# A two-adapter residual kernel whose first loads are dealt to other queues: ids on ScalarE's, three of A0's eight on SyncE's, ten warm-up products for thirteen

## The chip, the core and the metric

The kernel runs on one core of a Trainium2 chip. The metric is the device time of one execution in microseconds, the median of several runs; lower is better. Five engines work side by side: TensorE (PE) for products, VectorE (DVE), ScalarE (ACT) and GpSimd (POOL) for elementwise work, and SyncE (SP), which only issues transfers. ACT and POOL issue transfers too. Each engine works through its own queue in the order written, and engines wait for one another by semaphores.

## The reference

Eight sequences of 512 rows and 2048 features. Each picks by number a rank-16 adapter of a first set (8 pairs) and one of a second set (16 pairs):

```python
# x: (8, 512, 2048); A0: (8, 2048, 16); B0: (8, 16, 2048); W: (2048, 2048); A1: (16, 2048, 16); B1: (16, 16, 2048)
x = x + einsum('bnr,bor->bno', einsum('bni,bri->bnr', x, B0[ids0]), A0[ids0])
x = x + x @ W + einsum('bsr,bro->bso', einsum('bsi,bir->bsr', x, A1[ids1]), B1[ids1])
```

All is float32, and both scalings are 1.

## The kernel before

The identity is added to the diagonal tiles of W, so that the residual `x + x @ W` becomes one product. Every float32 operand is split in two parts of a shorter format, `hi` (a cast, on ScalarE) and `lo` (operand less `hi`, on VectorE), and a product is the three products hi·hi, lo·hi and hi·lo, added up in PSUM. The large product runs by Strassen's scheme: seven products of half-size blocks (one level of it in `one_level` for the first four sequences, two levels later in the program for the other four). A product has eight units; a unit is one tile of W (128 x 1024, double-buffered as `w_hi`, `w_lo`) against one piece of x.

Only the start is touched, in `one_level`. In the listing:

- `gpsimd` builds `eye`, waits for the numbers (`ids_loaded`), and then, one number after the other, reads it with `value_load` and issues one load of 128 KB: eight of A0 (into `a0_raw`, a part of buffer `u3`, which the trace calls `u`), then B0's and A1's rows for the first sequence (`load_in`, into `in_raw`, semaphore `in_loaded`), then eight of A1.
- `sync` loads the numbers, unit 0's W tile in two halves (`w_raw[0]`), unit 1's W and x, then waits for `w_hi_done` 2 and loads unit 2's, waits for `in_loaded` and loads unit 3's, and then A21, the block from which a sum with A11 is formed (`load_a21`).
- `scalar` loads x's first piece in two halves, casts them to `b_hi`, and W's halves to `w_hi[0]`. Later in its queue stand, in this order, the casts of unit 1, two of A0 (`a0_split`), the input adapters (`in_split`), x and W of unit 2, and so on.
- `vector` adds the identity to W's halves (`eye_half`), forms `b_lo` (`x_half`) and `w_lo` (`w_half`), and then the same for later units. At unit 1 it also subtracts in A21 (`w_second`), ahead of the residuals of unit 3.
- `tensor` begins with `wake`, products of `eye` with itself whose result is not used. Then `first_units` (unit 0's and unit 1's tiles), unit 0's products with A0 (`p_mm`, line 1347), and the products with the input adapters (`in_mm`, line 1305), then unit 2 (line 1412) and the rest.

Semaphores with small counts order the start: `w_half_loaded`, `x_half_loaded`, `hi_half`, `lo_half`.

Of the kernel before, what the change touches and what calls it, by code (L numbers as in the profile page):

```python
# [22 lines left out]
ALU = mybir.AluOpType  # L23

P = 128
# [69 lines left out]
def one_level(nc, ctx, own, shared, xT, A0n, B0, W, A1, B1, yT):  # L95

    NB = shared.ids.shape[2]
    NA0, _, C, R = A0n.shape
# [5 lines left out]
    PAIRS = NB // 4  # L104
    LAST = PAIRS * PRODUCTS * UNITS
    BANKS, RAWS, STAGES = 5, 4, 4

    X_HALF, W_HALF = 1, 2
    EYE_HALF, X_LO_HALF, W_LO_HALF = 1, 2, 3

    def at(n):
        return n // (PRODUCTS * UNITS), n // UNITS % PRODUCTS, n % UNITS
# [143 lines left out]
    for n in range(unit(1, P1, 0), LAST):  # L256
# [13 lines left out]
        _, _, i, region = best  # L270
# [11 lines left out]
    def sem(name):  # L282
        return ctx.enter_context(nc.semaphore(name))
# [43 lines left out]
    ids_loaded = shared.ids_loaded  # L327
# [19 lines left out]
    g_stored = sem("g_stored")  # L347

    eye_done = shared.eye_done
    w_half_loaded = sem("w_half_loaded")  # L350
    x_half_loaded = sem("x_half_loaded")
    hi_half = sem("hi_half")
    lo_half = sem("lo_half")
# [131 lines left out]
    def gpsimd(pool, early):  # L485
# [72 lines left out]
            pool.dma_start(y_at(2 * p + 1, m), u2[:, m, :]).then_inc(u2_stored[m // 4], 16)  # L558

        pool.wait_ge(ids_loaded, 16)  # L560
        for b in range(NB):
            pool.dma_start(a0_raw[:, b, :, :], A0n[bass.ds(id0(b), 1), :, :, :].rearrange("a p c r -> (a p) c r")
                           ).then_inc(a0_loaded, 16)
        load_in(0)
# [47 lines left out]
    def sync(sp, early):  # L612
# [138 lines left out]
            sp.dma_start(w_ops[FIRST_OF[o], k, :, 2 * e:2 * e + 2, :], w_tile(n)[:, :, :]  # L751
                           ).then_inc(job_stored[place_of[n]], 16)

        sp.dma_start(ids[:, :, :], shared.ids_in).then_inc(ids_loaded, 16)

        for c, w_sem in ((0, w_half_loaded), (1, w_loaded[0])):
            sp.dma_start(w_raw[0][:, c:c + 1, :], unit_of(W[A11], 0)[:, c:c + 1, :]).then_inc(w_sem, 16)
        for u in range(1, 4):
            if u == 2:
                sp.wait_ge(w_hi_done, 2)  # L760
            if u == 3:
                sp.wait_ge(in_loaded, 32)
            load_raw(u)
            load_x(0, X11, u)
# [60 lines left out]
    def scalar(act, early):  # L825
# [28 lines left out]
        def a0_split(a, j):  # L854
            kh = a % 2
            if a:
                act.wait_ge(*unit_end(P_PRODUCTS[a - 1] * UNITS + 4 + j))
            act.wait_ge(a0_late_loaded if a == 3 else a0_loaded, 16 * NB)
            src = a0_late[:, :, 2 * j:2 * j + 2, :] if a == 3 else \
                a0_raw[:, :, kh * HC + 2 * j:kh * HC + 2 * j + 2, :]  # L860
            act.copy(a0_hi[:, 2 * j:2 * j + 2, :].rearrange("p c (b r) -> p c b r", b=NB),
                     src.rearrange("p b c r -> p c b r")).then_inc(a0_hi_done, 1)
# [57 lines left out]
        def fix(q):  # L920
# [5 lines left out]
            act.wait_ge(fix_mm_done, q + 1)  # L926
            act.copy(stage[s % STAGES][:, :], (j_ps, p_ps)[q % 2][:, :]).then_inc(fix_done, 1)

        for c, x_sem in ((0, x_half_loaded), (1, x_loaded[X11][0])):
            act.dma_start(x_raw[X11][:, c:c + 1, :], xT[0, 0, :, 0, c:c + 1, :]).then_inc(x_sem, 16)  # L930
        act.wait_ge(x_half_loaded, 16)
        act.copy(b_hi[:, 0, :], x_raw[X11][:, 0, :]).then_inc(hi_half, 1)
        act.wait_ge(lo_half, EYE_HALF)
        act.copy(w_hi[0][:, 0, :], w_raw[0][:, 0, :]).then_inc(hi_half, 1)
        act.wait_ge(x_loaded[X11][0], 16)
        act.copy(b_hi[:, 1, :], x_raw[X11][:, 1, :]).then_inc(x_hi_done, 1)
        act.wait_ge(presum_done, 1)
# [47 lines left out]
    def vector(dve, early):  # L985
        def w_add(n):

            p, o, u = at(n)
            raw = w_tile(n)
            dve.wait_ge(*w_came(n))  # L990
            use = keep_use(n)
            if two_blocks(p, o):
                if use is None:
                    dve.wait_ge(s2_loaded[u % 3], 16 * (u // 3 + 1))
                else:
                    dve.wait_ge(x_loaded[X21][use % 4], 16 * (use // 4 + 2))
                last = dve.tensor_tensor(raw[:, :, :], w_raw[n % RAWS][:, :, :], raw[:, :, :],
                                         ALU.subtract if o == P3 else ALU.add)
                if n not in begun:
                    last.then_inc(presum_done, 1)  # L1000
                    return
                last.then_inc(sum_begun, 1)
                dve.wait_ge(sum_begun, begun.index(n) + 1)
            for c in range(2):
                col = (2 * (u % 4) + c - 4 * (u // 4)) * P
                last = dve.tensor_tensor(raw[:, c, col:col + P], raw[:, c, col:col + P], eye[:, :], ALU.add)
            last.then_inc(presum_done, 1)
# [175 lines left out]
                dve.tensor_tensor(b, b, d, ALU.subtract).then_inc(job_summed, 1)  # L1183

        def eye_half(c):
            dve.wait_ge(*((w_loaded[0], 16) if c else (w_half_loaded, 16)))
            dve.tensor_tensor(w_raw[0][:, c, c * P:(c + 1) * P], w_raw[0][:, c, c * P:(c + 1) * P], eye[:, :],
                              ALU.add).then_inc(presum_done if c else lo_half, 1)

        def w_half(c):  # L1190
            dve.wait_ge(*((w_hi_done, 1) if c else (hi_half, W_HALF)))
            dve.tensor_tensor(w_lo[0][:, c, :], w_raw[0][:, c, :], w_hi[0][:, c, :].bitcast(F32), ALU.subtract
                              ).then_inc(w_ready if c else lo_half, 1)

        def x_half(c):
            dve.wait_ge(*((x_hi_done, 1) if c else (hi_half, X_HALF)))
            dve.tensor_tensor(b_lo[:, c, :], x_raw[X11][:, c, :], b_hi[:, c, :].bitcast(F32), ALU.subtract
                              ).then_inc(x_ready if c else lo_half, 1)

# [94 lines left out]
    def tensor(pe):  # L1294
# [64 lines left out]
        def first_units():  # L1359

            for c in range(2):
                for w, x in ((w_hi, b_hi), (w_hi, b_lo), (w_lo, b_hi)):
                    if x is b_lo:
                        pe.wait_ge(*((x_ready, 1) if c else (lo_half, X_LO_HALF)))
                    elif w is w_lo:
                        pe.wait_ge(*((w_ready, 1) if c else (lo_half, W_LO_HALF)))
                    elif c:
                        pe.wait_ge(w_hi_done, 1)
                        pe.wait_ge(x_hi_done, 1)
                    else:  # L1370
                        pe.wait_ge(hi_half, W_HALF)
                    for t in range(4):
                        pe.matmul(y_ps[t][:, :], w[0][:, c, t * P:(t + 1) * P], x[:, c, :],  # L1373
                                  start=(c == 0 and w is w_hi and x is b_hi), stop=False)
            pe.wait_ge(w_hi_done, 2)
            pe.wait_ge(x_hi_done, 2)
            for w, x in ((w_hi, b_hi), (w_lo, b_hi), (w_hi, b_lo)):
                if w is w_lo:
                    pe.wait_ge(w_ready, 2)
                if x is b_lo:  # L1380
                    pe.wait_ge(x_ready, 2)
                for t in range(4):
                    for c in range(2):
                        pe.matmul(y_ps[t][:, :], w[1][:, c, t * P:(t + 1) * P], x[:, 2 + c, :], start=False, stop=False)  # L1384

        def wake():

            pe.wait_ge(eye_done, 2)
            for _ in range(13):
                pe.matmul(j_ps[:, 0:P], eye[:, :], eye[:, :], start=True, stop=True)  # L1390

        wake()
# [1336 lines left out]
```

## Time and profile before

| | |
|---|---|
| median of 3 runs | 1297.2 us (1296.56 to 1297.44) |
| the profiled execution, its own time | 1297.05 us |
| its span, first to last instruction | 1294.9 us |
| TensorE busy | 1288.5 us |
| VectorE busy | 951.2 us |
| ScalarE busy | 459.1 us |
| GpSimd busy | 161.5 us |
| HBM read and written over the span | 244 GB/s |

All durations of the text come from this one profiled execution. Its span is 2.15 us shorter than its time; the difference lies around the span. Times of rows are counted from the first instruction. A matmul's end is modelled in the profile, so TensorE's pace is read from starts, not from ends.

### The profile page before, as it was taken

How to read it: one execution, taken by the hardware profiler on the slowest of the kernel's cores; microseconds unless marked ns; L12 is line 12 of the kernel's file. 1: busy time of each engine (PE TensorE's matmuls, PEld its weight loads, DVE VectorE, ACT ScalarE, POOL GpSimd, SP SyncE). 2: the span in 40 equal slices, each digit the busy share in tenths (PEclk: the TensorE clock that was granted, in tenths of full speed). 3: DMA queues.
4: the chain of work that ended last, by engine and by line, in shares of the span. 5: the costliest groups of instructions: out<-in, count | busy, mean ns of one | idle time of the engine just before them, and what ended most of it. 6: DMA issues, size and time to landing. Idle time of an engine off the chain costs nothing.

```text
span 1294.9 us, 15454 instructions
## 1 busy us (share of the span) xinstructions
PE 1288.5 (100%) x5694; PEld 1067.1 (82%) x5694; DVE 951.2 (73%) x1024; ACT 459.1 (35%) x542; POOL 161.5 (12%) x277
## 2 busy tenths in 40 slices
PE   9999999999999999999999999999999999999998
PEld 8888888888888888888888888888888888888887
DVE  4547757456784686877677866769898897778998
ACT  3422222223234422332232444333443345444451
POOL 3001120111033210001201200111100110100011
PEclk9999999999999999999999999999999999999999
DMA  7886877669999965668978573582965987867457
GB/s 276 302 292 210 300 248 236 232 216 316 361 368 223 290 230 192 211 229 290 368 238 312 188 264 106 194 273 108 257 239 195 361 262 220 238 164 249 132 180 194
DMA packets 86988, 316.05 MB, mean 244 GB/s; under 512 B 14898, under 2 KB 14898, under 8 KB 80514
## 3 DMA queue, kind: packets, MB, share of 16 engines
q1 hardware_dynamic: 61010, 245.92, 54.4%
q0 software_dynamic: 25616, 68.63, 18.9%
q8 instruction: 46, 0.75, 0.2%
q10 hardware_dynamic: 288, 0.52, 0.1%
q14 instruction: 28, 0.23, 0.0%
HBM read 212.96 MB, written 103.09 MB: 244 GB/s over the span
## 4 chain that ended last, share of the span: by engine, by line
PE 97%; DVE 1%; DMA 1%; issue 1%; ACT 0%; DVEq 0%; POOL 0%; ACTq 0%; POOLq 0%
PE ps L1412 45%; PE ps L2604 40%; PE ps L1347 3%; PE ps L1305 2%; PE ps L2553 2%; PE ps L1326 1%; PE ps L2539 1%; DMA out_y<-stage_all 1%; PE ps L1390 0%; PE ps L1373 0%; PE ps L1384 0%; DVE uq L2392 0%; DVE b_lo L2349 0%; DVE xq L2330 0%; DVE uq L2399 0%
## 5 line engine op out<-in xcount | busy, mean ns | idle before, releaser
L1412 PE MATMUL ps<-b_hi,w_hi 128*128 128x512 f32 x880 | 342.6, 389 | 0.0
L1412 PE MATMUL ps<-b_hi,w_lo 128*128 128x512 f32 x880 | 342.5, 389 | 0.0
L1412 PE MATMUL ps<-b_lo,w_hi 128*128 128x512 f32 x880 | 342.4, 389 | 0.0
L2604 PE MATMUL ps<-b_lo,w_hi 128*128 128x512 f32 x784 | 259.3, 389 | 0.0
L2604 PE MATMUL ps<-b_hi,w_hi 128*128 128x512 f32 x784 | 257.4, 389 | 0.2 <-DVE stage L2377 0.2
L2604 PE MATMUL ps<-b_hi,w_lo 128*128 128x512 f32 x784 | 257.4, 389 | 0.0
L1412 PEld LDWEIGHTS ps<-b_hi,w_lo 128*128 128x128 f32 x880 | 165.2, 188 | 34.5
L1412 PEld LDWEIGHTS ps<-b_lo,w_hi 128*128 128x128 f32 x880 | 165.2, 188 | 34.3
L1412 PEld LDWEIGHTS ps<-b_hi,w_hi 128*128 128x128 f32 x880 | 165.2, 188 | 34.3 <-issue 0.2
L2175 ACT CAST w_hi<-wq 128x1024 fp32r<-128x1024 f32 x98 | 103.3, 1054 | 219.3 <-PE ps L2604 206.4
L2604 PEld LDWEIGHTS ps<-b_hi,w_hi 128*128 128x128 f32 x784 | 147.1, 188 | 31.1 <-DVE stage L2377 0.6
L2604 PEld LDWEIGHTS ps<-b_lo,w_hi 128*128 128x128 f32 x784 | 147.2, 188 | 30.6
L2604 PEld LDWEIGHTS ps<-b_hi,w_lo 128*128 128x128 f32 x784 | 147.1, 188 | 30.6 <-DVE w_lo L2343 0.2
L2343 DVE TENSOR_TENSOR w_lo<-wq,w_hi 128x1024 fp32r<-128x1024 f32 x98 | 119.5, 1219 | 34.6 <-ACT w_hi L2175 34.3
L2349 DVE TENSOR_TENSOR b_lo<-xq,b_hi 128x1024 fp32r<-128x1024 f32 x98 | 119.5, 1219 | 5.8 <-ACT b_hi L2183 5.3
L1011 DVE TENSOR_TENSOR w_lo<-w_raw,w_hi 128x1024 fp32r<-128x1024 f32 x47 | 57.5, 1223 | 81.6 <-ACT w_hi L834 81.4
L2183 ACT CAST b_hi<-xq 128x1024 fp32r<-128x1024 f32 x98 | 103.0, 1051 | 36.5 <-DVE xq L2330 19.5
L834 ACT CAST w_hi<-w_raw 128x1024 fp32r<-128x1024 f32 x47 | 49.5, 1054 | 187.3 <-PE ps L1347 124.6
L1011 DVE TENSOR_TENSOR w_lo<-x_raw,w_hi 128x1024 fp32r<-128x1024 f32 x31 | 38.0, 1225 | 54.9 <-ACT w_hi L834 54.9
L834 ACT CAST w_hi<-x_raw 128x1024 fp32r<-128x1024 f32 x31 | 32.7, 1054 | 127.6 <-PE ps L1412 93.5
L1023 DVE TENSOR_TENSOR b_lo<-x_raw,b_hi 128x1024 fp32r<-128x1024 f32 x55 | 67.0, 1218 | 0.2 <-ACT b_hi L845 0.2
L2330 DVE TENSOR_TENSOR xq<-xq 128x2048 f32<-128x2048 f32 x28 | 63.9, 2283 | 0.1
(206 smaller groups left out, 1286.5 us busy)
## 6 DMA issues: line engine op xcount, KB each, us to landing
wq<-w_ops SPq DMA_DIRECT2D x28, 1024.0 KB, 4.9
x_raw<-in_xT SPq DMA_DIRECT2D x55, 512.0 KB, 6.9
w_raw<-in_W SPq DMA_DIRECT2D x54, 512.0 KB, 6.6
xq<-in_xT SPq DMA_DIRECT2D x44, 512.0 KB, 6.0
out_y<-stage POOLq DMA_DIRECT2D x38, 512.0 KB, 5.9
w_sum<-x_raw SPq DMA_DIRECT2D x24, 512.0 KB, 8.4
out_y<-stage_all POOLq DMA_DIRECT2D x48, 256.0 KB, 6.5
wq<-w_sum SPq DMA_DIRECT2D x12, 1024.0 KB, 7.2
```

What stands on the lines that cost most here:

```text
L834: act.copy(w_hi[n % 2][:, :, :], w_tile(n)[:, :, :]).then_inc(w_hi_done, 1)
L1011: dve.tensor_tensor(w_lo[n % 2][:, :, :], w_tile(n)[:, :, :], w_hi[n % 2][:, :, :].bitcast(F32), ALU.subtract).then_inc(w_ready, 1)
L1023: dve.tensor_tensor(b_lo[:, 2 * j:2 * j + 2, :], x_raw[i][:, 2 * j:2 * j + 2, :], b_hi[:, 2 * j:2 * j + 2, :].bitcast(F32), ALU.subtract). ...
L1305: last = pe.matmul(lr_ps[:, :], cols, x[:, c, :], start=(first and c == 0 and x is b_hi), stop=(half == 1 and c == HC - 1 and x is b_lo))
L1347: last = pe.matmul(p_ps[:, :], a0[:, 2 * j + c, :], w[n % 2][:, c, :], start=(j == 0 and c == 0 and k == 0), stop=(j == 3 and c == 1 and k ...
L1412: last = pe.matmul(bank[:, :], w[n % 2][:, c, t * P:(t + 1) * P], x[:, 2 * j + c, :], start=(j == 0 and c == 0 and w is w_hi and x is b_hi ...
L2175: act.copy(w_hi[:, h, :, :], w_half(q, h)).then_inc(w_hi_done, 1)
L2183: act.copy(b_hi[:, 2 * (q % 2) + j, :, :], xq[x_use(q)[0]][:, j, :, :]).then_inc(x_hi_done, 1)
L2330: dve.tensor_tensor(xq[dst][:, :, :, :], xq[a][:, :, :, :], xq[b][:, :, :, :], ALU.subtract).then_inc(x_summed, 1)
L2343: dve.tensor_tensor(w_lo[:, h, :, :], w_half(q, h), w_hi[:, h, :, :].bitcast(F32), ALU.subtract).then_inc(w_ready, 1)
L2349: dve.tensor_tensor(b_lo[:, slot, :, :], xq[x_use(q)[0]][:, j, :, :], b_hi[:, slot, :, :].bitcast(F32), ALU.subtract).then_inc(x_ready, 1)
L2604: last = pe.matmul(out, w[:, h, c, col:col + P], b[:, 2 * (q % 2) + c // 2, c % 2, :], start=(po in (Q1, Q2, Q5, Q3) and i == 0), stop=(i ...
```

## The change

The load of the numbers moves from SyncE's queue to the head of ScalarE's. The cast of W's first half to `w_hi[0]` moves from ScalarE to VectorE, which waits for its own addition before it. The first W half's semaphore is renamed `early_loaded` and also counts three loads of A0: GpSimd issues five of the eight, SyncE the other three, after it has seen the numbers and the first `w_hi_done`, and ahead of unit 2's loads. ScalarE's A0 casts wait for both semaphores. `wake` makes ten products instead of thirteen.

```diff
-    X_HALF, W_HALF = 1, 2
-    EYE_HALF, X_LO_HALF, W_LO_HALF = 1, 2, 3
+    A0_BY_POOL = 5
+    W_HALF, X_LO_HALF, W_LO_HALF = 1, 2, 3
...
-        for b in range(NB):
+        for b in range(A0_BY_POOL):
             pool.dma_start(a0_raw[:, b, :, :], A0n[bass.ds(id0(b), 1), :, :, :].rearrange("a p c r -> (a p) c r")
...
-        sp.dma_start(ids[:, :, :], shared.ids_in).then_inc(ids_loaded, 16)
...
-        for c, w_sem in ((0, w_half_loaded), (1, w_loaded[0])):
+        for c, w_sem in ((0, early_loaded), (1, w_loaded[0])):
...
             if u == 2:
+                sp.wait_ge(ids_loaded, 16)
+                sp.wait_ge(w_hi_done, 1)
+                for b in range(A0_BY_POOL, NB):
+                    a = sp.value_load(ids[0:1, 0, b:b + 1], min_val=0, max_val=NA0 - 1)
+                    sp.dma_start(a0_raw[:, b, :, :], A0n[bass.ds(a, 1), :, :, :].rearrange("a p c r -> (a p) c r")
+                                 ).then_inc(early_loaded, 16)
                 sp.wait_ge(w_hi_done, 2)
...
-            act.wait_ge(a0_late_loaded if a == 3 else a0_loaded, 16 * NB)
+            if a == 3:
+                act.wait_ge(a0_late_loaded, 16 * NB)
+            else:
+                act.wait_ge(a0_loaded, 16 * A0_BY_POOL)
+                act.wait_ge(early_loaded, 16 * (1 + NB - A0_BY_POOL))
...
+        act.dma_start(ids[:, :, :], shared.ids_in).then_inc(ids_loaded, 16)
...
-        act.wait_ge(lo_half, EYE_HALF)
-        act.copy(w_hi[0][:, 0, :], w_raw[0][:, 0, :]).then_inc(hi_half, 1)
...
         def eye_half(c):
...
+            last.then_inc(sum_begun, 1)
+            dve.wait_ge(sum_begun, 1)
+            dve.tensor_copy(w_hi[0][:, 0, :], w_raw[0][:, 0, :]).then_inc(lo_half, 1)
...
-            for _ in range(13):
+            for _ in range(10):
                 pe.matmul(j_ps[:, 0:P], eye[:, :], eye[:, :], start=True, stop=True)
```

SyncE's queue at the head of the program, before:

```order
L754 DMA ids<-in_ids 1x16
L757 DMA w_raw<-in_W 128x512 x2
L650 DMA w_raw<-in_W 128x1024
L628 DMA x_raw<-in_xT 128x1024
L650 DMA w_raw<-in_W 128x1024 [waits w_hi_done]
L628 DMA x_raw<-in_xT 128x1024
L650 DMA w_raw<-in_W 128x1024 [waits in_loaded]
```

and now; `TENSOR_LOAD` and the `ISA` rows are what `value_load` and the address of a load by number become:

```order
L756 DMA w_raw<-in_W 128x512 x2
L650 DMA w_raw<-in_W 128x1024
L628 DMA x_raw<-in_xT 128x1024
L762 TENSOR_LOAD ids [waits w_hi_done,ids_loaded]
L762 ISA x2
L763 ISA
L763 DMA u<-in_A0n 128x256
...
L650 DMA w_raw<-in_W 128x1024 [waits w_hi_done]
L628 DMA x_raw<-in_xT 128x1024
L650 DMA w_raw<-in_W 128x1024 [waits in_loaded]
```

The step of four rows from `TENSOR_LOAD` to the load of A0 stands there three times, between unit 1's loads and unit 2's. In GpSimd's queue the same step stands three times fewer, ahead of `load_in`.

VectorE's queue at the head of the program, before:

```order
L1187 TENSOR_TENSOR w_raw<-w_raw,eye 128x128 [waits w_half_loaded,eye_done]
L1197 TENSOR_TENSOR b_lo<-x_raw,b_hi 128x512 [waits hi_half]
L1192 TENSOR_TENSOR w_lo<-w_raw,w_hi 128x512 [waits hi_half]
L1187 TENSOR_TENSOR w_raw<-w_raw,eye 128x128 [waits w_loaded0]
L1197 TENSOR_TENSOR b_lo<-x_raw,b_hi 128x512 [waits x_hi_done]
```

and now:

```order
L1195 TENSOR_TENSOR w_raw<-w_raw,eye 128x128 [waits early_loaded,eye_done]
L1202 CAST w_hi<-w_raw 128x512 [waits sum_begun]
L1211 TENSOR_TENSOR b_lo<-x_raw,b_hi 128x512 [waits hi_half]
L1206 TENSOR_TENSOR w_lo<-w_raw,w_hi 128x512 [waits lo_half]
L1195 TENSOR_TENSOR w_raw<-w_raw,eye 128x128 [waits w_loaded0]
L1211 TENSOR_TENSOR b_lo<-x_raw,b_hi 128x512 [waits x_hi_done]
```

The cast of W's first half stands second, ahead of the two residuals; in ScalarE's queue it is gone from between the two casts of x's halves, and the load of the numbers stands first there.

## Rows read from the trace of the kernel before

**Rows 1.** The page, busy time of each engine: us, share, instructions.

```profile
PE 1288.5 (100%) x5694; PEld 1067.1 (82%) x5694; DVE 951.2 (73%) x1024; ACT 459.1 (35%) x542; POOL 161.5 (12%) x277
```

**Rows 2.** Waits of TensorE: us in total, times, longest.

```profile
PE ps L1390 <- POOL eye L488: 1.5, 1, 1.5
PE ps L1347 <- DVE stage_all L1153: 0.3, 1, 0.3
```

**Rows 3.** Timeline of TensorE: start us, us, engine, line, operation, tiles, count.

```profile
1.55 5.91 PE L1390 MATMUL ps<-eye 128*128 128x128 f32 x26 [1.55 <-POOL eye L488]
7.12 1.32 PE L1373 MATMUL ps<-b_hi,w_hi 128*128 128x512 f32 x4
...
7.59 0.85 PE L1373 MATMUL ps<-b_hi,w_hi 128*128 128x512 f32 x3
8.27 1.07 PE L1373 MATMUL ps<-b_lo,w_hi 128*128 128x512 f32 x4
...
18.25 0.39 PE L1347 MATMUL ps<-w_hi,a_hi 128*128 128x512 f32 x1
...
22.78 0.39 PE L1412 MATMUL ps<-b_hi,w_hi 128*128 128x512 f32 x1
...
30.49 0.42 PE L1412 MATMUL ps<-b_hi,w_hi 128*128 128x512 f32 x1
```

**Rows 4.** Timeline, loads issued by SP and ACT.

```profile
0.93 0.86 ACTq L930 DMA_DIRECT2D x_raw<-in_xT  x2
...
0.93 0.34 SPq L754 DMA_DIRECT2D ids<-in_ids  x1
...
1.33 0.83 SPq L757 DMA_DIRECT2D w_raw<-in_W  x2
...
10.70 0.33 SPq L650 DMA_DIRECT2D w_raw<-in_W  x1
11.07 0.43 SPq L628 DMA_DIRECT2D x_raw<-in_xT  x1
...
19.21 1.54 SPq L660 DMA_DIRECT2D x_raw<-in_W  x3
```

**Rows 5.** Timeline of ACT and DVE, first casts and residuals.

```profile
4.44 0.62 ACT L932 CAST b_hi<-x_raw 128x512 fp32r<-128x512 f32 x1 [1.34 <-DMA x_raw<-in_xT]
...
5.23 0.29 DVE L1187 TENSOR_TENSOR w_raw<-w_raw,eye 128x128 f32<-128x128 f32 x1 [3.11 <-DMA w_raw<-in_W]
...
6.21 0.69 DVE L1192 TENSOR_TENSOR w_lo<-w_raw,w_hi 128x512 fp32r<-128x512 f32 x1
...
7.14 0.62 ACT L938 CAST w_hi<-w_raw 128x512 fp32r<-128x512 f32 x1 [0.44 <-DVE w_raw L1187]
...
13.56 0.20 DVE L1248 COPY j_raw<-j_raw 128x64 f32<-128x64 f32 x1
```

**Rows 6.** Timeline of POOL: A0's fifth and eighth load, the input adapter's last.

```profile
9.32 0.54 POOL L562 DMA_DIRECT2D u<-in_A0n  x1 [0.62 <-issue]
...
12.76 0.54 POOL L562 DMA_DIRECT2D u<-in_A0n  x1 [0.61 <-issue]
...
15.44 0.54 POOL L501 DMA_DIRECT2D in_raw<-in_A  x1
```

**Rows 7.** Timeline of ACT and DVE ahead of units 2 and 3.

```profile
16.99 0.71 ACT L861 CAST a_hi<-u 128x256 fp32r<-128x256 f32 x2 [5.37 <-DMA u<-in_A0n]
18.37 0.71 ACT L880 CAST in_stk<-in_raw 128x256 fp32r<-128x256 f32 x2 [0.67 <-DMA in_raw<-in_A]
...
19.94 1.04 ACT L834 CAST w_hi<-w_raw 128x1024 fp32r<-128x1024 f32 x1
...
26.79 1.23 DVE L1016 TENSOR_TENSOR x_raw<-x_raw,w_raw 128x1024 f32<-128x1024 f32 x1 [4.03 <-DMA x_raw<-in_W]
...
29.07 1.22 DVE L1023 TENSOR_TENSOR b_lo<-x_raw,b_hi 128x1024 fp32r<-128x1024 f32 x1
```

**Rows 8.** Busy us of each engine in a stretch, then granted clock, DMA share, GB/s.

```profile
7.50:8.50 1.00, 1.00 (x5) 0.80 (x5) 0.90 (x2) 0.26 (x1) 0.39 (x2) 1.00 1.02 414
```

**Rows 9.** Loads issued from 0 to 30 us: count, KB each, median us to landing.

```profile
x_raw<-in_xT SPq DMA_DIRECT2D x3, 512.0 KB, 6.5
```

More of the change, by code:

```diff
@@ L349, in one_level @@
     eye_done = shared.eye_done
-    w_half_loaded = sem("w_half_loaded")
+    early_loaded = sem("early_loaded")
     x_half_loaded = sem("x_half_loaded")
@@ L1002, in w_add @@
                 last.then_inc(sum_begun, 1)
-                dve.wait_ge(sum_begun, begun.index(n) + 1)
+                dve.wait_ge(sum_begun, begun.index(n) + 2)
             for c in range(2):
@@ L1185, in eye_half @@
         def eye_half(c):
-            dve.wait_ge(*((w_loaded[0], 16) if c else (w_half_loaded, 16)))
-            dve.tensor_tensor(w_raw[0][:, c, c * P:(c + 1) * P], w_raw[0][:, c, c * P:(c + 1) * P], eye[:, :],
-                              ALU.add).then_inc(presum_done if c else lo_half, 1)
+            dve.wait_ge(*((w_loaded[0], 16) if c else (early_loaded, 16)))
+            last = dve.tensor_tensor(w_raw[0][:, c, c * P:(c + 1) * P], w_raw[0][:, c, c * P:(c + 1) * P], eye[:, :],
+                                     ALU.add)
+            if c:
+                last.then_inc(presum_done, 1)
+                return
+            last.then_inc(sum_begun, 1)
+            dve.wait_ge(sum_begun, 1)
+            dve.tensor_copy(w_hi[0][:, 0, :], w_raw[0][:, 0, :]).then_inc(lo_half, 1)
         def w_half(c):
-            dve.wait_ge(*((w_hi_done, 1) if c else (hi_half, W_HALF)))
+            dve.wait_ge(*((w_hi_done, 1) if c else (lo_half, W_HALF)))
             dve.tensor_tensor(w_lo[0][:, c, :], w_raw[0][:, c, :], w_hi[0][:, c, :].bitcast(F32), ALU.subtract
@@ L1195, in x_half @@
         def x_half(c):
-            dve.wait_ge(*((x_hi_done, 1) if c else (hi_half, X_HALF)))
+            dve.wait_ge(x_hi_done if c else hi_half, 1)
             dve.tensor_tensor(b_lo[:, c, :], x_raw[X11][:, c, :], b_hi[:, c, :].bitcast(F32), ALU.subtract
@@ L1370, in first_units @@
                     else:
-                        pe.wait_ge(hi_half, W_HALF)
+                        pe.wait_ge(hi_half, 1)
+                        pe.wait_ge(lo_half, W_HALF)
                     for t in range(4):
```

## The prediction, made before the change was run

> **What bounds the kernel now.** The page comes first: TensorE is busy for 1288.5 us of the span of 1294.9 [rows 1]. Its list of waits comes next: TensorE waits 1.5 us once, at the start, and the longest wait after that is 0.3 us [rows 2]. So a change to the start is worth only as much as it brings the first products forward, and only if nothing late takes that back before TensorE runs at its steady pace. The third view is therefore the start of TensorE's timeline [rows 3]: thirteen warm-up products from 1.55 to 7.12, the first real product at 7.12 straight behind them, products of unit 0's adapter part at 18.25, unit 2 at 22.78, unit 3 at 30.49. The fourth is what the other engines and queues do meanwhile [rows 4 to 7]: who brings the first operands, and how close the operands of units 2 and 3 come.
>
> **The warm-up: what goes.** Twenty-six records (two for a product) fill 7.12 - 1.55 = 5.57 us, which is 0.214 each and 0.428 for a product [rows 3]. Ten products end at 1.55 + 10 x 0.428 = 5.83. Three products, 1.28 us, go from the path. They did no work, but the clock must be followed: the granted clock reads 1.00 in the stretch where the pace changes [rows 8], so the level is read from spacing. The first real product takes 0.47 (7.12 to 7.59), then three start within 0.68 (7.59 to 8.27), 0.227 each [rows 3]: 0.47 for 512 columns is the 1.2 GHz level, 0.227 the 2.4 GHz level. TensorE had then been busy without a hole since 1.55, and rose at about 7.59. If it rises at the same moment now, real products from 5.83 to 7.59 run at the low level: 1.76 / 0.44 (between 0.428 and 0.47) is four. Before, one was done at 7.59; now four. Three products more, at 0.227 saved later, are **0.68 us**. The other 0.60 of the 1.28 is lost to the low level.
>
> **Are the operands there at 5.83?** The id load took 0.40 of SP's queue ahead of the W half (0.93 to 1.33) [rows 4]. It goes to ScalarE's queue, so the W half starts at 0.93 and the x half at about 1.33, in exchanged places. Before, the one issued at 0.93 was used at 4.44 and the one issued at 1.33 at 5.23 [rows 5]. Bounds for each are then 4.44 and 5.23; I take the W half at 4.6 and the x half at 5.1. b_hi is cast on ScalarE in 0.62 and is there at 5.7. On VectorE the W half takes 0.29 for the identity, then the new cast; no such cast stands in the trace. The nearest rows are a 128x64 copy of 0.20 and a 128x512 subtraction of 0.69 [rows 5]; I take the upper end, the same shape. 4.6 + 0.29 + 0.69 and some 0.1 of semaphores give w_hi at 5.7. Both stand just before 5.83. At the late ends (5.23 + 0.98 + 0.1) it is 6.3, which costs 0.47 us at the low level, about one product of the three, and leaves 0.4.
>
> **Behind it in VectorE's queue.** The new cast and its wait for VectorE's own addition hold the two residuals and the second identity addition. b_lo of the half then runs 5.8 to 6.5, w_lo to 7.2, the addition to 7.5. TensorE wants b_lo four products after 5.83, at 7.6, and w_lo at 8.5: both hidden, with 1 us each. ScalarE's cast of W's second half, 7.14 before [rows 5], comes at 7.5 and ends at 8.1; TensorE wants it at 9.4.
>
> **SP's queue: what is added.** SP now waits for that cast (8.1) and then reads three numbers and issues three loads ahead of the W and x loads of unit 2, which stood at 10.70 and 11.07 [rows 4]. POOL does one such step in 1.15 us (9.32 to 12.76 is three) [rows 6]; of a step on SP only the issue is seen, 0.33 to 0.43 [rows 4]. Bounds: 0.43 and 1.15; I take 1.1. Three are 3.3 us, to 11.4. Unit 2's loads go out at 11.4 and 11.8, 0.7 later. The x piece, at a median 6.5 to landing [rows 9], is there at 18.3, cast by 19.3. Unit 2's W cast began at 19.94, 2.84 before its products, behind unit 0's adapter products [rows 3, 7]; now it begins at 19.3, again 2.8 before 22.1. Hidden, but with almost no slack if the steps on SP are dearer.
>
> **A0 and POOL's queue: what is removed.** Before, the eighth A0 load went out at 12.76 and its use began at 16.99, 1.26 before the adapter products at 18.25 [rows 3, 6, 7]. TensorE now reaches them at 17.57 and needs A0 by 16.3. POOL's fifth load goes out at 9.32; SP's third at about 11, and with the same 4.23 it is used by 15.3. Hidden with 1 us. Behind them POOL's input adapter load moves from 15.44 to 12.0 (three steps of 1.15), and its use from 18.37 to 15 [rows 6, 7]. SP held unit 3's loads and A21's first for it (A21 at 19.21); these come 3 us earlier. That matters: unit 3's b_lo ended at 30.29 (29.07 + 1.22), 0.2 before unit 3's first product at 30.49, since VectorE stood before A21 until 26.79 [rows 3, 7]. Without this part 0.5 of the 0.68 would be eaten there; with it b_lo ends near 27.7.
>
> A rule that speaks against the change: the Trainium skill, SBUF — State Buffer, section "SBUF: two separate sides", says that a Vector copy of fp32 from SBUF to SBUF locks GpSimd out, so that DMAs issued from there stand until it ends. By it POOL's early A0 loads would come up to 0.69 later and the input adapter's with them, still 2.7 us earlier than before, and the sum would stay; it takes slack from the second and the fourth case below. No row here shows it: VectorE does no such cast in this stretch yet.
>
> **The sum.** 0.68 less up to 0.1 for rounding to whole products and semaphores: 0.65. The profiled execution took 1297.05 (span 1294.9, 2.15 around it), 0.15 under the median. 1297.05 - 0.65 = **1296.4**. The 0.3 us wait later in TensorE's list [rows 2] stands on stores that follow TensorE's own pace and moves with it. What a measurement of this kernel can tell from no change is about 0.2%, 2.6 us; the gain is a quarter of that, and could not exceed 1.3 plus that small wait.
>
> **Rivals.** *Absorbed* (the change does not do what it says): the operands come at the late ends or later, so that the first product stands at 7, or A21 still lands near 26.8 because the earlier A1 and SP loads share the DMA engines, and unit 3 waits. Then only the 0.2 at unit 3 remains: 1296.9 to 1297.2, say 1297.1. For it: unit 3's lead of 0.2. Against it: the input adapter's load leaves 3.4 us sooner, and ScalarE sat 5.37 us before the eighth A0 load [rows 7].
> *The clock rises sooner*: if TensorE is at the 2.4 GHz level by 5.83, all of 1.28 is gained: 1295.8. Then b_lo (6.5) is wanted at 6.74 and unit 1 at 11.3, about when its x piece is cast. Against it: this trace shows 7.59 and only one start.
> The Trainium skill, TensorE: Matmul & The Clock Gate, section "What's actually happening", says that the rise is set by time and not by the number of products, and that its moment differs between runs of one kernel. By it 0.68 and 1.28 would both occur in different executions. One trace cannot show that; the three times before, 1296.56 to 1297.44, leave room for it.
> *Slower, by SP's reads*: a read of a number on SP, never seen here, costs more than on POOL. It decides from about 1.2 us a step: unit 2's x piece then lands at 18.6, its lead is used up, and each further us of the chain is one of TensorE. At 2.1 a step (6.3 us, x piece issued at 14.8, landed at 21.3, cast and split as before 2.5 us later than needed) the gain turns into +1.8 net: 1298.9. At 2.5 a step it is +3: 1300.1. Against it: POOL's whole step is 1.15.
>
> **How the numbers follow.** Forecast 0.62, absorbed 0.20, sooner clock 0.10, slower 0.07, 0.01 for more. The range reaches from the sooner clock with the runs' own spread under the median (1295.8 - 0.5) to the absorbed case with the spread above it (1297.1 + 0.5): 1295.3 to 1297.6. The first three lie within 0.2%, and half of the slower case: 0.95; slower 0.04, faster 0.01.
>
> **What would show it.** Right: first real product near 5.85 with four at the low spacing, adapter products at 17.6, no new wait of TensorE up to 31. SP's three A0 issues between 8 and 11.4 at about 1.1 apart; A21's first issue near 16; b_lo of unit 3 ended by 28. Wrong: a hole between the last warm-up product and the first real one, a TensorE wait at units 1 to 3, or SP's issues 2 us apart.

## The result, and the profile after

| | before | after |
|---|---|---|
| median of 17 executions each | 1297.31 us | 1300.03 us |
| profiled execution, its span | 1297.05, 1294.9 us | 1300.88, 1299.3 us |
| first real product | 7.12 | 6.57 |
| unit 0's adapter products | 18.25 | 20.07 |
| unit 2's first product | 22.78 | 26.47 |

The ratio is 1.0021, with a 95% interval of 1.0014 to 1.0027: the kernel is 2.7 us slower, and no less than 1.8. The forecast was 0.65 faster. The profiled execution lies 0.85 above its own median, so its waits are somewhat longer than usual; a second profile, of an execution of 1299.12, had the same waits in the same places, with 0.8 at unit 2 in place of 1.7 and 0.4 ahead of the second half in place of 1.1. One execution of a variant below (1430.5 us) and one of the kernel before beside it (2184.5) ran at mean clocks of 0.85 and 0.56 and count in no ratio.

Busy time of each engine, from the page, for [rows 1]: TensorE's busy time is the same, 1288.9 for 1288.5, so nearly all of the loss is waiting.

```profile
PE 1288.9 (99%) x5688; PEld 1065.9 (82%) x5688; DVE 952.0 (73%) x1025; ACT 458.5 (35%) x541; POOL 159.9 (12%) x274
```

Waits of TensorE of 0.3 us and more (us in total, times, longest), for [rows 2]:

```profile
PE ps L1427 <- DVE w_lo L1019: 1.7, 1, 1.7
PE ps L1405 <- POOL eye L488: 1.6, 1, 1.6
PE ps L1388 <- ACT w_hi L946: 1.1, 1, 1.1
PE ps L1361 <- DVE stage_all L1161: 0.5, 1, 0.5
PE ps L1388 <- ACT b_hi L942: 0.4, 1, 0.4
PE ps L1399 <- ACT b_hi L850: 0.3, 1, 0.3
```

Four of these were not there: before the first product (L942), before unit 0's second half (L946), before unit 1 (L850), and before unit 2 (L1019). TensorE's timeline shows where they stand, for [rows 3]:

```profile
6.57 1.68 PE L1388 MATMUL ps<-b_hi,w_hi 128*128 128x512 f32 x4 [0.38 <-ACT b_hi L942]
8.09 1.07 PE L1388 MATMUL ps<-b_lo,w_hi 128*128 128x512 f32 x4
8.99 1.07 PE L1388 MATMUL ps<-b_hi,w_lo 128*128 128x512 f32 x4
11.18 1.19 PE L1388 MATMUL ps<-b_hi,w_hi 128*128 128x512 f32 x4 [1.11 <-ACT w_hi L946]
12.21 1.08 PE L1388 MATMUL ps<-b_lo,w_hi 128*128 128x512 f32 x4
13.13 1.07 PE L1388 MATMUL ps<-b_hi,w_lo 128*128 128x512 f32 x4
14.51 2.09 PE L1399 MATMUL ps<-b_hi,w_hi 128*128 128x512 f32 x8 [0.31 <-ACT b_hi L850]
16.44 1.99 PE L1399 MATMUL ps<-b_hi,w_lo 128*128 128x512 f32 x8
...
20.07 0.39 PE L1361 MATMUL ps<-w_hi,a_hi 128*128 128x512 f32 x1
...
24.38 0.39 PE L1319 MATMUL ps<-b_lo,in_stk 128*128 128x512 f32 x1
26.47 0.50 PE L1427 MATMUL ps<-b_hi,w_hi 128*128 128x512 f32 x1 [1.70 <-DVE w_lo L1019]
```

Holes (idle stretches of TensorE) are best counted by starts, at 0.227 us a product, since the ends are modelled. The ten warm-up products end at 5.83 (1.55 + 10 x 0.428), so the first hole is 6.57 - 5.83 = 0.74. The second half could have begun at 8.99 + 4 x 0.227 = 9.90: 1.28. Unit 1 at 13.13 + 0.91 = 14.04: 0.47. Unit 2 at 24.61: 1.86. Together 4.35. Three products less give back 1.28. Slow products at starts cost 0.6 more than before: the first four take 1.52 (8.09 - 6.57) where they took 1.15, and the first groups after the second and third hole take 0.12 and 0.11 over their 0.91 and 1.82. 4.35 - 1.28 + 0.60 = 3.67, and unit 2 does start 3.69 later.

Why, is read from the loads that SyncE and ScalarE issue (start, us, queue), and ScalarE's first casts, for [rows 4, 5]:

```profile
0.93 0.52 ACTq L938 DMA_DIRECT2D ids<-in_ids  x1
1.48 0.83 ACTq L940 DMA_DIRECT2D x_raw<-in_xT  x2
...
5.90 0.62 ACT L942 CAST b_hi<-x_raw 128x512 fp32r<-128x512 f32 x1 [2.27 <-DMA x_raw<-in_xT]
9.99 0.62 ACT L944 CAST b_hi<-x_raw 128x512 fp32r<-128x512 f32 x1 [3.47 <-DMA x_raw<-in_xT]
10.51 0.61 ACT L946 CAST w_hi<-w_raw 128x512 fp32r<-128x512 f32 x1
```

```profile
0.94 0.86 SPq L756 DMA_DIRECT2D w_raw<-in_W  x2
1.85 0.42 SPq L650 DMA_DIRECT2D w_raw<-in_W  x1
...
12.16 2.58 SPq L763 DMA_DIRECT2D u<-in_A0n  x3
14.78 0.43 SPq L650 DMA_DIRECT2D w_raw<-in_W  x1
15.26 0.43 SPq L628 DMA_DIRECT2D x_raw<-in_xT  x1
...
17.29 2.47 SPq L660 DMA_DIRECT2D x_raw<-in_W  x3
```

The ids take ScalarE's queue for 0.52 us. The two x halves follow at 1.48 and 1.87, where they stood at 0.93 and 1.34. ScalarE waits 3.47 us for the second one, which is there at 9.96 (5.71 before). The cast of W's second half (L946) stands behind that cast in ScalarE's order, though its own data came at 5.70; it ends at 11.12 (7.76 before). Its end raises `w_hi_done`, for which SyncE waits before it reads its numbers: three A0 issues from 12.16, and unit 2's loads at 14.78 and 15.26 (10.70 and 11.07 before). From there the chain goes on to unit 2, in ScalarE's and VectorE's timelines, for [rows 5, 7]:

```profile
22.97 1.05 ACT L850 CAST b_hi<-x_raw 128x1024 fp32r<-128x1024 f32 x1 [3.33 <-DMA x_raw<-in_xT]
```

```profile
4.99 0.43 DVE L1202 CAST w_hi<-w_raw 128x512 fp32r<-128x512 f32 x1
...
25.20 1.22 DVE L1019 TENSOR_TENSOR w_lo<-w_raw,w_hi 128x1024 fp32r<-128x1024 f32 x1
...
28.45 1.23 DVE L1024 TENSOR_TENSOR x_raw<-x_raw,w_raw 128x1024 f32<-128x1024 f32 x1 [1.70 <-DMA x_raw<-in_W]
```

The x piece arrives at 22.95, `w_lo` ends at 26.42, and unit 2 begins at 26.47.

What held the second x half for 8 us? It was issued 0.02 us behind unit 1's W piece of 512 KB (1.87 and 1.85), on another queue. The DMA queues in the microsecond in which, before, the half had been landing (packets, MB, share of 16 engines; q1 is SyncE's, q10 ScalarE's). Before, from 4 to 5 us:

```profile
q10 hardware_dynamic: 117, 0.21, 54.9%
q1 hardware_dynamic: 85, 0.16, 48.8%
```

and after, from 6 to 7 us:

```profile
q1 hardware_dynamic: 49, 0.19, 54.5%
q10 hardware_dynamic: 40, 0.08, 32.9%
```

After, the two queues move nearly as many packets (from 7 to 8 us, 55 and 55), but one of q1 (unit 1's pieces) has 0.19 / 49 = 4 KB and one of q10 has 2 KB, so the x half gets 0.08 MB in a microsecond, where q10 got 0.21 as it ran beside W's halves, with 2 KB packets in both. The half's 256 KB and the W piece's 512 KB are then 128 packets each, and they land 0.38 apart, at 9.96 and 9.58. The Trainium skill, DMA: Bandwidth & Descriptors, section "Queues, rings and completion order", says that a DMA engine takes the queues in turn and finishes a packet before it goes to the next; nearly equal counts agree with that.

### The profile page after: what moved, and what is told of

Its sections match the earlier page's. It is cut to its first block, busy times and chain, and to the rows that moved or that the text cites. A ratio compares the mean times of both kernels' runs of the same rounds, so it can differ in the third digit from the quotient of the medians.

```text
span 1299.3 us, 15450 instructions
## 1 busy us (share of the span) xinstructions
PE 1288.9 (99%) x5688; PEld 1065.9 (82%) x5688; DVE 952.0 (73%) x1025; ACT 458.5 (35%) x541; POOL 159.9 (12%) x274
## 4 chain that ended last, share of the span: by engine, by line
PE 95%; DMA 2%; DVE 2%; issue 1%; ACT 0%; SPq 0%; DVEq 0%; ACTq 0%
PE ps L1427 45%; PE ps L2619 39%; PE ps L1361 3%; PE ps L2568 2%; PE ps L1319 2%; DMA x_raw<-in_xT 1%; PE ps L1340 1%; PE ps L2554 1%; DMA out_y<-stage_all 1%; DVE uq L2407 0%; DVE b_lo L2364 0%; DVE xq L2345 0%; DVE uq L2414 0%; PE ps L1368 0%; DVE stage L2392 0%
## 5 line engine op out<-in xcount | busy, mean ns | idle before, releaser
L1019 DVE TENSOR_TENSOR w_lo<-w_raw,w_hi 128x1024 fp32r<-128x1024 f32 x47 | 57.5, 1223 | 85.3 <-ACT w_hi L839 85.1
L1019 DVE TENSOR_TENSOR w_lo<-x_raw,w_hi 128x1024 fp32r<-128x1024 f32 x31 | 38.0, 1225 | 54.8 <-ACT w_hi L839 54.8
```

The costliest lines, as they stand in the source:

```text
L1019: dve.tensor_tensor(w_lo[n % 2][:, :, :], w_tile(n)[:, :, :], w_hi[n % 2][:, :, :].bitcast(F32), ALU.subtract).then_inc(w_ready, 1)
```

## The experiments

Each was set against the kernel before on the same chip (medians 1297.2 to 1297.5). A ratio is to the kernel before, with its 95% interval.

**The delayed x half: four edits.** The ids behind the x halves on ScalarE's queue, else as after:

```diff
-        act.dma_start(ids[:, :, :], shared.ids_in).then_inc(ids_loaded, 16)
         for c, x_sem in ((0, x_half_loaded), (1, x_loaded[X11][0])):
             act.dma_start(x_raw[X11][:, c:c + 1, :], xT[0, 0, :, 0, c:c + 1, :]).then_inc(x_sem, 16)
+        act.dma_start(ids[:, :, :], shared.ids_in).then_inc(ids_loaded, 16)
```

> The changed kernel with one edit: on ScalarE's queue the load of the numbers stands behind the two x halves instead of ahead of them. Theory Q (queue): the numbers' load ahead of the x halves put the second x half's issue (1.87 us) just behind SyncE's 512 KB W load of unit 1 (1.85), with which it then shared the DMA engines, so that it landed at 9.96 instead of 5.71, and all later waits follow from that. Q expects: second x half used near 6.1, ScalarE's second W cast done near 8, SyncE's three A0 issues between 8.3 and 10.9, no TensorE wait over 0.3 us in units 0 to 3, and 1296.5 us. Theory S (SyncE's steps): three reads and loads ahead of unit 2's loads delay those by themselves. S expects: the waits up to 15 us gone, but a wait of 1.5 us or more at unit 2, and 1298.3 us or more.

Measured: 1300.06, ratio 1.0026 (1.0017 to 1.0035). The time did not move, though the waits of the start went: in the profile, of its fastest execution (1297.89), the first product starts at 5.84, as forecast, and no wait follows until the A0 products. GpSimd and ScalarE, with the one new wait of TensorE:

```profile
7.30 0.71 POOL L562 DMA_DIRECT2D u<-in_A0n  x1 [5.80 <-issue]
```

```profile
18.30 0.71 ACT L870 CAST a_hi<-u 128x256 fp32r<-128x256 f32 x2 [7.68 <-DMA u<-in_A0n]
```

```profile
PE ps L1361 <- DVE a_lo L1098: 1.3, 1, 1.3
```

The 64 bytes of the numbers now land behind the x halves, GpSimd starts its A0 loads at 7.30 (4.66 before, 3.69 after), and A0's products wait. (The 4.66 belongs to the one profiled execution of the kernel before: in five other kernels with the ids at the head of SyncE's queue, such as ten products alone, the first A0 load starts at 3.69 or 3.70. So the move of the ids brought GpSimd's loads no gain.) A second profile of this kernel, of an execution of 1298.62:

> The same kernel as a1_ids_last (numbers behind the x halves on ScalarE's queue), a second look, since its first profile was of its fastest execution (1297.89 against a median of 1300.06). Theory H: where it is slower, the A0 chain is later and the wait ahead of A0's products is longer than the 1.5 us seen, and TensorE falls back to the 1.2 GHz level behind it. Then a second stretch at that level stands in the trace near 20 us and the time is 1299.5 or more. Rival: only the first rise comes later than 7.7 us; then products at the low level stand past 8 us and no new wait.

It had the same wait, 1.8, and no stretch at the low clock level behind it, so neither expectation was met. One wait was traded for another; why the median stands 2.2 and 1.4 us above these two executions is open (below).

The second x half on SyncE's queue, at the same 1.85 us but ahead of unit 1's W piece:

```diff
+        sp.dma_start(x_raw[X11][:, 1:2, :], xT[0, 0, :, 0, 1:2, :]).then_inc(x_loaded[X11][0], 16)
         for u in range(1, 4):
...
-        for c, x_sem in ((0, x_half_loaded), (1, x_loaded[X11][0])):
-            act.dma_start(x_raw[X11][:, c:c + 1, :], xT[0, 0, :, 0, c:c + 1, :]).then_inc(x_sem, 16)
+        act.dma_start(x_raw[X11][:, 0:1, :], xT[0, 0, :, 0, 0:1, :]).then_inc(x_half_loaded, 16)
```

> The changed kernel with one edit: the second x half is issued by SyncE, behind the two W halves and ahead of unit 1's W, instead of by ScalarE; the numbers stay ahead of the first x half on ScalarE's queue. Q expects: the second x half lands near 6.5 to 7 although it is issued no earlier than before, since unit 1's W now stands behind it; no wait near 11; SyncE's A0 issues from about 8.7; 1296.9 us. S expects: unit 2 still waits 1.5 us; 1298.5 us.

Measured: 1297.60, ratio 1.0004 (0.9995 to 1.0013), 2.4 under the changed kernel. Issued at the same moment, the half is there at 6.44 in place of 9.96. This edit changes the queue and the place at once; but with the ids last the half stayed on ScalarE's queue, went out at 1.37, 0.48 ahead of the W piece, and was there at 5.84. So the place is what counts. ScalarE's timeline and SyncE's:

```profile
6.47 0.62 ACT L944 CAST b_hi<-x_raw 128x512 fp32r<-128x512 f32 x1
```

```profile
9.67 2.58 SPq L764 DMA_DIRECT2D u<-in_A0n  x3
12.30 0.43 SPq L650 DMA_DIRECT2D w_raw<-in_W  x1
12.77 0.43 SPq L628 DMA_DIRECT2D x_raw<-in_xT  x1
```

The holes at 11 and 14 us are gone. The one ahead of the first product (6.50) is not, nor the one at unit 2 (1.5 in this profile, of an execution 1.1 above the median). The latter is a second cause, below.

The kernel before with nothing but the ids moved to the head of ScalarE's queue:

> The kernel before with one part of the change alone: the load of the numbers at the head of ScalarE's queue instead of SyncE's; thirteen warm-up products, eight A0 loads by GpSimd, W's cast on ScalarE. Theory Q (the numbers ahead of the x halves put the second x half behind unit 1's W at the DMA engines): the second x half lands at 9 or later instead of 5.71, TensorE waits 1 us or more between the two halves' products, unit 2's W goes out 1.5 us or more later; 1298.8 us. Rival (this part is harmless alone, the loss needs SyncE's A0 loads): 1297.3 us, no wait over 0.3 us up to 31 us.

Measured: 1298.50, ratio 1.0009 (1.0000 to 1.0018). The second half lands at 9.32 here too, and TensorE has 0.7 + 0.4 of waits for ScalarE's W casts, 0.3 before unit 1 and 0.6 at unit 3. And the reverse, the changed kernel with the ids back at the head of SyncE's queue:

> The changed kernel with one edit: the load of the numbers back at the head of SyncE's queue; the cast on VectorE, the three A0 loads on SyncE and the ten warm-up products stay. Theory Q alone (the numbers' place is the whole loss): no wait of TensorE in units 0 to 3, 1296.6 us. Q with D (the DMA engines are full from 14 us, so SyncE's later issue and GpSimd's earlier A1 loads make unit 2's x late whatever came before): x halves used at 4.5 and 5.8, first product near 6.0, but unit 2 begins near 23.3 as it did with SyncE's A0 loads alone, behind a wait of about 1.2 us; 1297.8 us.

Measured: 1297.81, ratio 1.0003 (0.9994 to 1.0013), 2.2 under the changed kernel. The halves land at 4.37 and 5.66, and the first product starts at 6.07. One wait of 0.9 is left at unit 2.

**SyncE's part.** All eight A0 loads by GpSimd, else as after (`A0_BY_POOL = 8`):

> The changed kernel with one edit: GpSimd issues all eight A0 loads again, SyncE none. Q expects: first product near 6.57 and a wait of about 1.1 us at the second half's products (near 11.2) stay, and the wait at the first unit's end; unit 2's loads go out near 12.4 instead of 14.8; about 1298.7 us. S expects: unit 2 no longer waits and the time is back at 1297.2 us or under.

Measured: 1298.23, ratio 1.0007 (0.9998 to 1.0016). The early holes stay; unit 2 has no wait, unit 3 one of 0.5. The same with the second x half on SyncE's queue:

> The changed kernel with two edits: the second x half is issued by SyncE ahead of unit 1's W, and all eight A0 loads by GpSimd, so SyncE reads no numbers. If the order of the early loads and SyncE's A0 steps together are the whole loss, nothing of it is left: first product near 6.5, no TensorE wait over 0.4 us at the second half, at unit 1 and at unit 2, 1296.8 us. If the cast on VectorE or the ten warm-up products also cost, 1297.6 us or more.

Measured: 1297.57, ratio 1.0002 (0.9993 to 1.0011), the early waits down to one of 0.4. So from the changed kernel one remedy gives 1.8, the other 2.4, and both give 2.5, not 4.2: they work on one chain. The late cast starts SyncE's steps 2.5 us later (12.16 for 9.67), but the steps leave a wait at unit 2 even where the cast is on time, so how the 2.7 divides between the two is not shown.

The three A0 loads on SyncE alone, in the kernel before:

```diff
+                sp.wait_ge(ids_loaded, 16)
+                sp.wait_ge(w_hi_done, 1)
+                for b in range(A0_BY_POOL, NB):
+                    a = sp.value_load(ids[0:1, 0, b:b + 1], min_val=0, max_val=NA0 - 1)
...
```

> The kernel before with one part of the change alone: SyncE reads three numbers and issues three of A0's eight loads ahead of unit 2's loads; the numbers stay on SyncE's queue, thirteen warm-up products, W's cast on ScalarE. The prediction's view (GpSimd's chain was what held A21 and unit 3): the input adapters land 3 us earlier, A21's first load is issued near 16 and is used near 23.5, unit 3's residual ends near 27; 1297.2 us, since without an earlier start nothing can be gained. Theory D (the DMA engines are full from 14 to 27 us): A21 is issued 3 us earlier but still used at 26 or later, unit 2's x lands 2 us later than before, at 18 or after, and TensorE waits 0.3 us or more at unit 2; 1297.4 us or more.

Measured: 1297.88, ratio 1.0007 (0.9998 to 1.0016). Where nothing delays the cast, SyncE's issues stand at 8.79 to 11.04 and unit 2's loads at 11.42 and 11.89, within 0.1 of the forecast. But they land at 18.35 and 19.82, 6.9 and 7.9 us after issue, where the kernel before needs 4.3 and 5.2, and unit 2 waits 0.5. A21's first load goes out 3.1 us sooner; SyncE's issue of the three and VectorE's use of the first:

```profile
16.10 1.78 SPq L661 DMA_DIRECT2D x_raw<-in_W  x3
```

```profile
26.31 1.22 DVE L1027 TENSOR_TENSOR x_raw<-x_raw,w_raw 128x1024 f32<-128x1024 f32 x1 [2.69 <-DMA x_raw<-in_W]
```

VectorE takes the first at 26.31, before at 26.79 [rows 7]: of the 3.1 us, 0.5 are left. The DMA share from 14 to 27 us (the two numbers after the clock's 1.00 are DMA share and GB/s) tells why; first the kernel before, then the changed kernel with the half on SyncE's queue (in this one it is 0.95):

```profile
14.00:27.00 13.00, 13.00 (x59) 10.78 (x58) 4.42 (x8) 6.04 (x10) 5.36 (x10) 1.00 0.80 281
```

```profile
14.00:27.00 13.00, 11.41 (x50) 8.79 (x49) 4.33 (x8) 6.24 (x11) 3.23 (x6) 1.00 0.96 356
```

The engines that carry the transfers were 0.80 busy and are now nearly full: what is brought forward stands beside what was urgent. The next kernel makes GpSimd's A1 loads wait until unit 2's x piece has landed and been cast:

```diff
+        pool.wait_ge(x_hi_done, 3)
```

(with the second x half on SyncE's queue)

> The changed kernel with two edits: the second x half by SyncE ahead of unit 1's W, and GpSimd's eight A1 loads (not used before 31 us) held until unit 2's x has been cast. SyncE keeps its three A0 loads. Theory D (full DMA engines: with three steps fewer, GpSimd's A1 loads and SyncE's next loads come earlier and share the engines with unit 2's x, which landed 7.85 us after its issue instead of 5.23): unit 2's x lands within 6.5 us of its issue at about 12.8, the 1.6 us wait at unit 2 shrinks under 0.6, 1296.7 us. Rival S (only the later issue counts): the wait at unit 2 stays at 1.2 us or more, 1297.6 us.

Measured: 1297.73, ratio 1.0004 (0.9995 to 1.0013). Unit 2's x piece, issued at 12.80, lands at 18.39, in 5.6 us (12.77, 20.62 and 7.85 without the hold), and A21 comes 4 us sooner:

```profile
18.41 1.05 ACT L852 CAST b_hi<-x_raw 128x1024 fp32r<-128x1024 f32 x1 [1.63 <-DMA x_raw<-in_xT]
```

```profile
22.67 1.23 DVE L1025 TENSOR_TENSOR x_raw<-x_raw,w_raw 128x1024 f32<-128x1024 f32 x1 [0.35 <-DMA x_raw<-in_W]
```

No wait at unit 2 is left in the profile, so A1's loads were part of what stood beside the x piece. How large a part is not shown: this profile is of the fastest of eleven executions (1296.68), the one without the hold of a slower one (1298.72), and the median is no better than without the hold. With the ids back on SyncE's queue the hold brings less (below).

**The small parts alone.** Ten warm-up products in the kernel before:

> The kernel before with one part of the change alone: ten warm-up products instead of thirteen. The first real product should start near 6.25, when both casts stand, instead of 7.12. If units 2 and 3 have the small leads read before (0.3 and 0.2 us), the gain is taken back there: 1297.2 us, with waits at unit 2 or 3. If they do not bind: 1296.8 us. If the hole ahead of the first product keeps the low clock longer: 1297.8 us.

Measured: 1297.45, ratio 1.0001 (0.9992 to 1.0010). The first product starts at 6.35, 0.8 sooner; A0's products wait 0.8. Their eighth load, issued at 11.81, lands at 17.38 (12.76 and 16.97 before). Thirteen in the changed kernel:

> The changed kernel with one edit: thirteen warm-up products instead of ten. Q expects: the first real product starts near 7.1 straight behind the last warm-up product, the wait at the second half's products stays where it is (near 11.2), and the time is that of the changed kernel within 0.3 us (1300.0). Rival W (the hole behind the ten warm-up products costs by the low clock level): about 0.6 us or more faster, 1299.4.

Measured: 1299.24, ratio 1.0017 (1.0008 to 1.0026). The median is 0.8 under the changed kernel's, nearer to the rival's 1299.4 than to 1300.0, but the two intervals overlap (1.0014 to 1.0027 there). So the warm-up is not the main cause; a small share of the loss is neither shown nor excluded. In this profile the first product starts at 6.58 and not near 7.1, since the clock rose early (below). The cast on VectorE alone, in the kernel before:

> The kernel before with one part of the change alone: the cast of W's first half on VectorE instead of ScalarE; the numbers on SyncE's queue, eight A0 loads by GpSimd, thirteen warm-up products. The cast takes 0.43 us on VectorE and its residuals begin 0.3 us later; TensorE works on warm-up products until 7.1 and waits for neither: 1297.3 us, no change. Rival (the cast in VectorE's queue delays the second half's addition and with it unit 1): a wait at the second half's products, 1297.9 us.

Measured: 1296.84, ratio 0.9998 (0.9988 to 1.0007): no loss. The path was another than expected, as the clock rose early here too: the first product starts at 6.13, and A0's products wait 0.6.

**Attempts at a better order.** The ids on GpSimd's queue, behind the identity, with A1 held:

```diff
+        pool.dma_start(ids[:, :, :], shared.ids_in).then_inc(ids_loaded, 16)
...
+        pool.wait_ge(x_hi_done, 3)
...
-        act.dma_start(ids[:, :, :], shared.ids_in).then_inc(ids_loaded, 16)
```

> The changed kernel with two edits: GpSimd itself issues the load of the numbers, behind the identity, so neither the x halves nor the W halves stand behind it; and the A1 loads are held until unit 2's x has been cast. Both theories together (Q and D): x halves used at 4.5 and 5.9, first product near 5.85, no wait of TensorE over 0.3 us in units 0 to 3, 1296.5 us. If the numbers come later than 5 us from GpSimd's queue, the first A0 load goes out after 6 and a wait appears ahead of A0's products; 1297.5 us.

Measured: 1300.62, ratio 1.0029 (1.0018 to 1.0040). Issued at 1.63, the ids land at 7.44, and A0's products wait 2.5. Behind this hole the clock fell; TensorE's timeline and a stretch of it (granted clock 0.50, the 1.2 GHz level):

```profile
20.14 0.50 PE L1362 MATMUL ps<-w_hi,a_hi 128*128 128x512 f32 x1 [2.53 <-DVE a_lo L1099]
...
21.08 0.63 PE L1362 MATMUL ps<-w_hi,a_hi 128*128 128x512 f32 x1
21.51 0.63 PE L1362 MATMUL ps<-w_lo,a_hi 128*128 128x512 f32 x1
```

```profile
20.80:24.10 3.30, 3.30 (x10) 2.56 (x9) 2.27 (x4) 2.13 (x3) 0.54 (x1) 0.50 0.89 299
```

From 21.08 to 24.07 seven products stand 0.43 apart, not 0.227: another 1.4 us. Last, the ids back on SyncE's queue and A1 held:

> The changed kernel with two edits: the load of the numbers back at the head of SyncE's queue, and GpSimd's A1 loads held until unit 2's x has been cast. If Q and D are the whole loss: first product near 6.0, no wait of TensorE over 0.3 us in units 0 to 3, unit 2 begins near 22.0, 1296.6 us, faster than both kernels. If something else in the change costs: 1297.5 us or more with a wait that neither explains.

Measured: 1297.32, ratio 1.0001 (0.9992 to 1.0011). The forecast gain is not there, and a wait is left at unit 2; TensorE's wait and ScalarE's cast:

```profile
PE ps L1427 <- DVE w_lo L1019: 0.4, 1, 0.4
```

```profile
19.10 1.05 ACT L851 CAST b_hi<-x_raw 128x1024 fp32r<-128x1024 f32 x1 [2.47 <-DMA x_raw<-in_xT]
```

The x piece goes out at 12.40 and takes 6.7 us with A1 held, 7.4 without (ids back), so A1's loads are not the whole of its delay. Unit 3's loads and A21, which SyncE now issues right behind it (13.86 to 16.26), stand beside it too. With the ids on GpSimd's queue, where neither A1's loads nor unit 3's stood beside it, the piece still took 7.0, beside late A0 loads; so no one load is shown to be the cause, only that the engines are busy. No variant could be told from the kernel before as faster.

And a second profile of the changed kernel:

> The changed kernel as it is, a second look. Theory Q and D: the second x half again lands 3 us or more later than the first, TensorE waits about 1 us near 11 and 1 us or more at unit 2; 1299 to 1301 us. If the first profile was of an odd execution, one of the two waits is gone.

It is the execution of 1299.12 named above: the second half lands at 9.41, SyncE's A0 issues begin at 11.61, and unit 2 starts at 24.97. The profiles, at 1300.88 and 1299.12, lie on both sides of the median and show one chain.

## Why the prediction was wrong, step by step

**The step that failed first**, on the load of the ids: "It goes to ScalarE's queue, so the W half starts at 0.93 and the x half at about 1.33, in exchanged places." The row of loads said x2 on each queue [rows 4], and only the first x half was followed. The second moves too, from 1.34 to 1.87, and so from ahead of unit 1's W piece (2.21 before) to just behind it (1.85). It landed at 9.96; it was given no bounds at all. Even the first half, at 5.88, missed its bounds of 4.44 and 5.23: it went out at 1.48 and not at 1.33, and it stood behind both W halves (0.94 and 1.38), where before it went out ahead of them. ScalarE's second W cast was put at 8.1 and ended at 11.12. The half sent at the same time ahead of W (-2.4 us) and the ids back (-2.2) take nearly the whole loss away, which shows this as the main cause; by itself it is about half of the loss, since the ids alone cost 1.3 (ratio 1.0000 to 1.0018).

**The step that failed second**: "these come 3 us earlier", of unit 3's loads and A21, and unit 2's x piece "at a median 6.5 to landing [rows 9], is there at 18.3". A21's issue did come earlier (17.29 after, 16.10 in the part alone, 19.21 before), its use hardly or not (28.45, 26.31 and 26.79), and the x piece needed 7.7 to 7.9. With the cast undelayed (ids back) the x piece went out at 12.13, 0.3 from the forecast, and landed at 19.57, 1.3 late: that is the 0.9 left at unit 2. The median of 6.5 is that of three loads of the kernel before, where the DMA share from 14 to 27 us was 0.80; in the changed kernel it is 0.94. The sum had no term for A1's loads, which now start at 11.81 (16.59 before). The rival "absorbed" had this mechanism, but put it at unit 3 and priced it at no more than the gain.

**The slower rival** had the place right (unit 2's x piece) and the price wrong: the reads on SyncE are not dear. Three issues take 2.58 from the first's start to the last's end, so a step is (2.58 - 0.34) / 2 = 1.12, where 1.1 was taken. That its 1300.1, for steps of 2.5, lies beside the measured 1300.03 is luck.

**Steps that held.** The cast on VectorE took 0.43, between its bounds of 0.20 and 0.69, and alone costs nothing. In the changed kernel the pace changed about 7.7, near the forecast 7.59, and three products ran at the low level. That is luck in part: with thirteen products, with all A0 loads on GpSimd and with the half on SyncE's queue the spacing was already that of the high level before 5.8. And with the halves on time (ids last) the first product stood at 5.84, four at the low level, as forecast. The cast does hold up GpSimd's loads, at a small price: the second load goes out beside the cast (4.99 to 5.42):

```profile
4.89 0.64 POOL L562 DMA_DIRECT2D u<-in_A0n  x1 [0.49 <-issue]
```

Its issue ends 0.12 us after the cast, and so it does in the five other profiles in which the cast begins just behind the start of that issue; without a cast beside it (ids alone) the same issue took 0.57. So the bound of 0.69 came to 0.07, up to 0.10 in the others. The Trainium skill, SBUF — State Buffer, section "SBUF: two separate sides", has GpSimd's DMAs stand until such a copy ends; these ends agree.

**The small gain was not there either.** Ten products alone brought the first product 0.8 forward, and A0's products then waited 0.8, since without SyncE's three loads A0 lands no sooner. With those loads and with the halves on time (ids back, 6.07 for the first product) the gain went at unit 2. So the ten products needed the earlier A0, and the earlier A0 brought with it the loads that filled the DMA engines.

**What stays open.** The parts alone give ratios of 9, 7, 1 and -2 ten-thousandths, 15 or 1.9 us of the 2.7; each is uncertain by about 9, so that the rest comes from their meeting is likely from the remedies, which don't add up, but not settled. Why the ids-last kernel's median is 1300.06 when its two profiles read 1297.89 and 1298.62 is not shown: its longer executions have a mean clock of 0.997 to 0.998, as the kernel of the fallen clock has, and a hole of 1.3 to 1.8 at the same place, but none of them was caught in a trace. Nor is it known why the hold of A1 left the time where it was, or how the delay of unit 2's x piece divides between A1's loads and those of unit 3 and A21.

## What to carry to other kernels

When a load is put ahead in a queue, follow every transfer behind it there, and ask what stands on the neighbouring queues at its new time: 0.5 us at issue became 4.3 us at landing, because a 512 KB load was now ahead. An issue that comes sooner is worth something only where the DMA engines have room, so read the DMA share of the stretch into which it moves before taking a landing time from it. Where several chains end within a microsecond of their use, a gain at the first of them is taken back at the next.

## What the runs showed that was not expected

- Two hardware queues shared the DMA engines by packets and not by bytes: 49 packets of 4 KB beside 40 of 2 KB in a microsecond, so the load with the larger packets got twice the bytes.
- A load of 64 bytes had no right of way. On GpSimd's queue, issued at 1.63 behind larger loads of other queues, it landed at 7.44 (GpSimd's queue is of another kind, `software_dynamic`, and how much of that is due to the kind is not shown); behind the two x halves on ScalarE's, GpSimd's first use came at 7.30, with it at the head of that queue at 3.69.
- The moment at which the clock rises differs from execution to execution. The twenty-six warm-up records took 5.91 us before [rows 3]; in the cast alone and in the thirteen products they took 4.51 and 4.91:

```profile
1.55 4.51 PE L1404 MATMUL ps<-eye 128*128 128x128 f32 x26 [1.55 <-POOL eye L488]
```

```profile
1.55 4.91 PE L1405 MATMUL ps<-eye 128*128 128x128 f32 x26 [1.55 <-POOL eye L488]
```

The Trainium skill, TensorE: Matmul & The Clock Gate, section "What's actually happening", says that the moment differs between runs of one kernel. These rows are of three kernels whose TensorE starts alike, at 1.55, and agree so far; the two profiles of the changed kernel, with the rise at about 7.7 and 7.8, do not show it. A fixed number of warm-up products was worth a different amount in each of these three executions.
